# A macaron transformer layer on eight cores: head cut into pieces, softmax sums inverted on 64 partitions, a new order of work with warm-up and filler matmuls

## The chip, the cores and the metric

The kernel runs on one Trainium2 chip (trn2), one program on all 8 of its cores; each core takes one of the eight sequences of the batch, with its own copy of the weights, and the cores exchange nothing. The metric is device time in microseconds (us) of the slowest core. Of each core five engines are spoken of: PE (TensorE, matmuls), DVE (VectorE), ACT (ScalarE), POOL (GpSimd) and SP (SyncE, which here issues all DMAs).

## The reference

The input `x` is (8, 1024, 256). One layer is computed:

```
x = x + 0.5 * ffn(layernorm(x))
x = x + attn(layernorm(x))
x = x + 0.5 * ffn(layernorm(x))
ffn(y)  = (silu(y @ wg.T) * (y @ wu.T)) @ wd.T        # hidden 768, int32 weights / 127
attn(y): q3, k3 = y @ wq, y @ wk  (16 heads of 3);  v = y @ wv  (16 heads of 16)
         scores = q3.k3 * scale + (q3.dir) * (k3.dir)  # causal
         out = softmax(scores) @ v;  attn = out @ wo
```

## The kernel before, in words

**Tiling.** A core's 1024 rows are two chunks of 512 (c = 0, 1), each of four tiles of 128 rows. There are six layernorms (l = 0 to 5: first feed-forward, attention, second feed-forward, each for chunk 0 and 1) and four feed-forward passes (q = 0, 1 before the attention, 2, 3 behind it). The attention of a chunk has four groups of four heads, so eight groups in all (a = 0 to 7).

**Precision.** Feed-forward operands are split into a high and a low part (`x_hi`, `x_lo`, `h_hi`, `h_lo`), multiplied one after the other into the same PSUM bank. The integer weights are cast to `w_hi`; whether a low part of them is needed is found at run time: DVE takes the largest weight (`int_max`), compares it (`above`), PE sums the flags over partitions, DVE writes `flag`, and PE and POOL read it and branch. With these inputs the branch without low weights is taken. Before the branch PE does 18 matmuls of the first three gate and up tiles each; everything else of PE stands behind it.

**A feed-forward pass.** Stats (`ST`, L803), aggregate (`AG`, L809), 1/std on POOL (`RS`, L613 to L616), normalise (`NO`, L816, writes `xn`), transposes on PE (`XT`, L952), copies to `x_hi` (`XC`, L703, ACT) and `x_lo` (`XL`, L824, DVE). Then for m = 0 to 5: gate and up products (`G`, `U`, L902, four matmuls of 512 columns each), the activation (`SI`, L711), product (`HM`, L841), `h_hi` (`HH`, L717, ACT) and `h_lo` (`HL`, L647, POOL). The down projection (`D`) runs tile by tile (i = 0 to 3): for each tile all six m, 12 matmuls of 256 columns, then the residual (`RE`, L849) is added for that tile. Of `D` for any tile the last two matmuls need the last `h_lo`.

**Attention.** `QK` gives q and k of three numbers a head, split into three bf16 parts (`Q0`, `Q1`, `Q2`, `Q3`); SP saves them to DRAM (`SV`) and loads them back as rows (`LD`), 27 rows to a head group. Of each group a first pass of row strips (`MX`, L1002, with mask matmuls L1015) gives scores of which DVE takes row maxima (`MR`, L868); POOL splits the maxima (`MP`), PE and ACT place them into three more rows (`MT`, `MC`). A second pass (`S`) gives the transposed scores, ACT takes exp (`EX`, L749) and PE multiplies with v and a block of ones (`PV`, L1041) into `o_ps`, so that rows of outputs and rows of sums stand side by side, each sum 16 times. ACT copies them out (`O`, L758), SP moves outputs and sums to `o_c` and `sums` (`OM`, L582 and L584, four pairs of DMAs a group), both of 128 partitions by 512. For each half of the channels (kc) DVE inverts `sums` (`RC`, L880), POOL multiplies (`ON`, L679), PE projects (`WO`, L902 with `w_o`) and DVE adds the residual (`WR`, L886).

**Order.** Each engine's queue is in program order; the order is written by a planner (`Plan`, `plan`): every task has an engine, a cost in ns, what it comes after, a rank and the PSUM banks that it takes (seven, plus `o_ps`); the planner plays time forward and takes, whenever an engine is free, the startable task of lowest rank. `RANK` holds the ranks; `MOST` and `HELD` limit how many banks a kind may hold. The planner only sets the order; at run time semaphores decide.

## Time and profile before

| | us |
|---|---|
| median of 3 runs | 257.29 (256.27 to 257.93) |
| the profiled execution, whole time | 256.34 |
| its span on the slowest core (core 2), first to last instruction | 254.2 |
| spans of the eight cores | 251.1 to 254.2 |
| PE busy / DVE busy / ACT busy / POOL busy | 219.9 / 170.6 / 132.7 / 60.5 |

All times within the kernel are us from the start of that span; the whole time of the profiled execution is 2.1 us longer than the span. Busy time of PE is modelled and includes matmuls that stream side by side on different rows of the array. The granted clock (PEclk) is 1.0 at 2.4 GHz and 0.5 at 1.2 GHz.

### The profile page before, as it was taken

To read this page: it belongs to the slowest core of one execution; us is meant where nothing else is said; L and a number is where in the kernel's file an instruction comes from. 1 tells how busy PE (TensorE), PEld (TensorE's weight loads), DVE (VectorE), ACT (ScalarE), POOL (GpSimd) and SP (SyncE) were. 2 spreads that over 40 slices of the span, in tenths; PEclk is the share of its full clock that TensorE was granted. 3 is DMA by queue.
4 is the path that set the end of the run, shared out by engine and by line. 5 is a ranking of instruction groups with operands and counts; after the bars stand their busy time and mean duration, and the time that the engine had idled before them with its cause. 6 is when DMAs were issued, how large, how long until landed. Compare 5 with 4: busy or idle time off the path is not lost.

```text
span 254.2 us, 4228 instructions; the slowest of 8 cores (251.1 to 254.2 us)
## 1 busy us (share of the span) xinstructions
PE 219.9 (87%) x1506; PEld 124.2 (49%) x1506; DVE 170.6 (67%) x351; ACT 132.7 (52%) x255; POOL 60.5 (24%) x91
## 2 busy tenths in 40 slices
PE   0177979997969899999999999999989995979782
PEld 0155769686634444333324433332322683968582
DVE  1796945532797799999999999998500278642411
ACT  2262651551015766687775477778999642043600
POOL 6602661445023111003001200101100037302810
PEclk9999999997988999999858999999999998899957
DMA  5970000043102420110210001001000010020011
GB/s 155 279 201 2 0 4 0 0 139 108 37 0 83 126 72 4 38 46 12 50 26 0 3 3 44 0 0 28 15 23 21 17 26 1 0 85 0 0 41 46
DMA packets 10710, 11.04 MB, mean 43 GB/s; under 512 B 2368, under 2 KB 9152, under 8 KB 10688
## 3 DMA queue, kind: packets, MB, share of 16 engines
q1 hardware_dynamic: 10688, 10.75, 14.9%
q8 instruction: 14, 0.23, 0.4%
q14 instruction: 8, 0.07, 0.1%
HBM read 5.83 MB, written 2.82 MB: 34 GB/s over the span
## 4 chain that ended last, share of the span: by engine, by line
PE 35%; DVE 26%; issue 24%; POOL 9%; DMA 2%; ACT 2%; POOLq 1%; DVEq 0%; ACTq 0%
PE banks L902 18%; DVE maxima L868 11%; PE banks L1002 8%; POOL h_lo L647 6%; DVE maxima_own L868 5%; PE banks L1015 5%; PE o_ps L1041 3%; DVE xn L816 2%; DMA x<-x_in 2%; DVE stats L803 2%; PE banks L952 1%; DVE int_max L767 1%; POOL o_c L679 1%; DVE x_lo L824 1%; POOL rstd L616 1%
## 5 line engine op out<-in xcount | busy, mean ns | idle before, releaser
L749 ACT ACTIVATE probs<-banks 128x512 f32<-128x512 f32 (+1 forms) x160 | 78.6, 616 | 23.4 <-PE banks L1015 13.4
L868 DVE TENSOR_REDUCE maxima<-banks 128x1 f32<-128x512 f32 (+3 forms) x128 | 65.9, 581 | 1.9 <-PE banks L1015 1.4
L902 PE MATMUL banks<-x_hi,w_hi 128*128 128x512 f32 x96 | 39.3, 418 | 4.6 <-DVE x_lo L824 4.6
L1002 PE MATMUL banks<-k_rows,q_rows 27*128 27x512 bf16 (+3 forms) x192 | 39.5, 346 | 2.0 <-ACT probs L749 1.1
L647 POOL TENSOR_TENSOR h_lo<-h_sb,h_hi 128x512 fp32r<-128x512 f32 x24 | 30.4, 1286 | 45.0 <-ACT h_hi L717 45.0
L1041 PE MATMUL o_ps<-probs,v_aug 128*32 128x512 f32 (+3 forms) x384 | 39.7, 506 | 0.3 <-ACT probs L749 0.2
L902 PE MATMUL banks<-x_lo,w_hi 128*128 128x512 f32 x96 | 37.5, 399 | 1.3 <-issue 1.3
L1002 PE MATMUL banks<-q_rows,k_rows 30*128 30x512 bf16 (+3 forms) x192 | 36.1, 342 | 0.6 <-ACT probs L749 0.6
L902 PE MATMUL banks<-w_hi,h_hi 128*128 128x256 f32 x96 | 28.2, 324 | 4.2 <-POOL h_lo L647 2.9
L841 DVE TENSOR_TENSOR h_sb<-act_sb,banks 128x512 f32<-128x512 f32 x24 | 16.1, 682 | 18.5 <-PE banks L902 10.9
L717 ACT CAST h_hi<-h_sb 128x512 fp32r<-128x512 f32 x24 | 14.8, 620 | 25.4 <-DVE h_sb L841 25.4
L902 PE MATMUL banks<-w_hi,h_lo 128*128 128x256 f32 x96 | 27.0, 311 | 0.0
L868 DVE TENSOR_REDUCE maxima_own<-banks 128x1 f32<-128x384 f32 (+2 forms) x64 | 26.1, 481 | 0.4 <-PE banks L1015 0.4
L902 PEld LDWEIGHTS banks<-w_hi,h_hi 128*128 128x128 f32 x96 | 21.3, 222 | 6.0 <-POOL h_lo L647 4.0
L902 PEld LDWEIGHTS banks<-x_hi,w_hi 128*128 128x128 f32 x96 | 19.0, 198 | 10.3 <-DVE x_lo L824 5.6
L849 DVE SCALAR_TENSOR_TENSOR x<-banks,x 128x256 f32<-128x256 f32 x16 | 6.8, 424 | 22.2 <-PE banks L902 22.1
L902 PEld LDWEIGHTS banks<-w_hi,h_lo 128*128 128x128 f32 x96 | 21.3, 222 | 0.1
L1002 PEld LDWEIGHTS banks<-k_rows,q_rows 27*128 27x128 bf16 x192 | 10.5, 92 | 22.1 <-DVE maxima L868 6.7
L902 PEld LDWEIGHTS banks<-x_lo,w_hi 128*128 128x128 f32 x96 | 18.5, 194 | 5.3 <-issue 1.8
L952 PE MATMUL banks<-ident,xn 128*128 128x128 f32 x48 | 8.6, 312 | 13.6 <-DVE xn L816 11.9
L1002 PEld LDWEIGHTS banks<-q_rows,k_rows 30*128 30x128 bf16 x192 | 9.4, 92 | 20.4 <-ACT probs L749 8.4
L1015 PE MATMUL banks<-future,ident_bf 128*128 128x128 bf16 (+1 forms) x96 | 19.4, 254 | 0.0
(77 smaller groups left out, 230.4 us busy)
## 6 DMA issues: line engine op xcount, KB each, us to landing
x<-x_in SPq DMA_DIRECT2D x2, 512.0 KB, 9.0
o_c<-o_t SPq DMA_DIRECT2D x32, 32.0 KB, 1.9
sums<-o_t SPq DMA_DIRECT2D x32, 32.0 KB, 1.9
out<-x SPq DMA_DIRECT2D x4, 256.0 KB, 2.5
q_rows_dram<-qk_parts SPq DMA_DIRECT2D x6, 144.0 KB, 2.3
k_rows_dram<-qk_parts SPq DMA_DIRECT2D x6, 144.0 KB, 2.5
q_rows<-q_rows_dram SPq DMA_DIRECT2D x8, 108.0 KB
k_rows<-k_rows_dram SPq DMA_DIRECT2D x8, 108.0 KB
```

The source lines that it names most:

```text
L647: nc.gpsimd.tensor_tensor(h_lo[:, m, :], h_sb[:, m % 3, :], h_hi[:, m, :], ALU.subtract).then_inc(hlo_done, 1)
L717: nc.scalar.copy(h_hi[:, m, :], h_sb[:, m % 3, :]).then_inc(hhi_done, 1)
L749: nc.scalar.activation(probs[:, unit % PROBS, j, 0:n], bank(("S", a, u, j))[:, 0:n], ACT.Exp).then_inc(exp_done, 1)
L803: nc.vector.bn_stats(stats[:, l % 2, i, :], x[:, l % NCH * TPC + i, :]).then_inc(stats_done, 1)
L841: nc.vector.tensor_tensor(h_sb[:, m % 3, :], act_sb[:, m % 3, :], bank(("U", q, m)), ALU.mult).then_inc(h_done, 1)
L849: nc.vector.scalar_tensor_tensor(out=row, in0=bank(("D", q, i))[:, 0:C], scalar=s, in1=row, op0=ALU.mult, op1=ALU.add).then_inc(res_done, 1)
L868: last = nc.vector.tensor_reduce(to, bank(("MX", a, u, j))[:, o:o + n], AX_X, ALU.max)
L902: op = nc.tensor.matmul(to, stationary, moving, start=(first and k == 0), stop=(last and k == len(ops) - 1))
L952: last = nc.tensor.transpose(bank(key)[:, i * P:(i + 1) * P], xn[l % 2][:, i, kc * P:(kc + 1) * P], ident[:, :])
L1002: op = nc.tensor.matmul(bank(key)[:, o:o + width], stationary, moving, start=(n == 0), stop=last)
L1015: nc.tensor.matmul(blocks[:, masks[0]:masks[-1] + 1:step, :], ident_bf[:, :], repeated(mask, len(masks)), start=False, stop=True).then_inc ...
L1041: last = nc.tensor.matmul(o_ps[ROWS * j:ROWS * (j + 1), f:f + n], v_aug[:, t, g * HPG + j, :], probs[:, (E0[a] + u) % PROBS, j, o:o + n], ...
```

## The change

It rewrites the following, all at once:

- **Head.** The first chunk of x is loaded as four tiles, each weight matrix in three pieces of 128x512 (gate and up piece by piece in turn, then down), with a semaphore each. `int_max` is taken of each piece from the integers as loaded, no longer from `w_hi`, so it waits for no cast. The casts (`HW`) and the waits of PE are by piece. Stats of a tile begin when that tile is there. The flag is reduced ahead of the folding of the small weights (`FOLD`).
- **POOL in the head.** The memsets of `q_rows`, `v_aug` and the masks are one task (`FILL`) that waits until the first normalising is done; `RS` of the second layernorm comes ahead of the branch. The planner starts no `NO` while POOL has a task.
- **Clock.** PE gets 22 matmuls of 128x512 on a constant tile at the very start (`WU`), 6 more behind the first transposes, and nine filler matmuls of 128x256 (`FI`) where the planner finds PE with little work: three and five near the first row strips, one ahead of the last gate products.
- **Halves.** `D` runs m by m: for each m two tasks of four matmuls (tiles 0 and 1, tiles 2 and 3), each pair of tiles sharing one bank, so two banks are held through a pass. `RE`, `V`, `VC`, `WO` and `WR` work on two tiles at once (512 columns).
- **Sums.** `OM` takes one of the 16 equal rows of sums and lays it on 8 partitions of 64 columns; `sums` is now 64 partitions by 64 columns per half of channels. `RC` inverts 64x64. PE spreads the result over 128 partitions by eight matmuls of 64 columns with a 0/1 matrix `spread` (`RB`), which POOL makes once, and DVE multiplies from the PSUM bank (`ON`, now on DVE, 128x512).
- **Rows.** `q_rows`, `k_rows` and their DRAM copies are laid out by chunk, with the heads in an order that makes each row of a load one run of 2048 numbers.
- **Planner.** New ranks, one per pass or chunk, and the exp table's successor is loaded by a task of its own (`TB`) behind the last exp.

The core of the diff:

```diff
+WEIGHTS = tuple((n, j) for j in range(PIECES) for n in range(2)) + tuple((2, j) for j in range(PIECES))
-RANK = {"FFN": (19.9, 19.7, 39.2, 37.2), "DOWN": 3.8, "V": 18.5, "MX": 6.0, "S": 17.1, "PV": 19.2, "WO": 14.2,
+RANK = {"FFN": (28.2, 34.4, 128.5, -12.9), "DOWN": (4.9, 39.4, -41.5, -63.5), "V": (34.4, 21.7), "MX": (-0.7, 7.6),
...
         def possible(key):
+            if key[0] == "NO" and free["gpsimd"] > now:
+                return False
...
                 if not heads:
+                    if (engine == "tensor" and ("BR",) in ready_at and any(kinds.values()) and pick_banks(1)
+                            and recent() < RANK["BUSY"] * self.WINDOW / 100):
+                        key = ("FI", fillers)
...
-    add("gpsimd", ("FILL",), 2800, 0.5, after=[("RS", 0)])
+    add("gpsimd", ("FILL",), 4600, 0.5, after=[("NO", 0, TPC - 1)])
+    add("gpsimd", ("SP",), 1500, 3, after=[("FILL",)])
...
+            for h in range(2):
+                add("tensor", ("D", q, m, h), 475, RANK["FFN"][q] - RANK["DOWN"][q],
+                    after=[("HL", q, m), ("HW", 2, m // 2), ("BR",)], banks=0 if m else 1)
...
-            add("vector", ("RC", c, k), 3270, 1, after=[("OM", b, j) for b in (a - 1, a) for j in range(HPG)])
-            add("gpsimd", ("ON", c, k), 1230, 0.5, after=[("RC", c, k)])
+            add("vector", ("RC", c, k), 480, 1, after=[("OM", b, j) for b in (a - 1, a) for j in range(HPG)])
+            add("tensor", ("RB", c, k), 900, 1, after=[("RC", c, k), ("SP",)], banks=1)
+            add("vector", ("ON", c, k), 610, 0.5, after=[("RB", c, k)], frees=[(("RB", c, k), None)])
...
-                    dve.wait_ge(hi_done, n + 1)
-                    nc.vector.tensor_reduce(int_max[:, n:n + 1], w_hi[:, parts[n]].bitcast(F32), AX_X, ALU.max,
+                    dve.wait_ge(int_loaded[n, j], 16)
+                    nc.vector.tensor_reduce(int_max[:, at:at + 1], piece(w_ints, n, j), AX_XY, ALU.max,
...
-                    sp.dma_start(sums[r:r + HD, g // KC, :],
-                                 o_t[a % 2][ROWS * j + HD:ROWS * j + 2 * HD, :]).then_inc(o_moved[c][g], 16)
+                    r = g % KC * HPG + j
+                    sp.dma_start(sums[r:RS_ROWS:RS_ROWS // BLOCKS, c * KC + g // KC, :],
+                                 o_t[a % 2][ROWS * j + HD:ROWS * j + HD + 1, :].rearrange(
+                                     "p (b n) -> p b n", b=BLOCKS)).then_inc(o_moved[c][g], 16)
...
+                elif kind == "ON":
+                    c, kc = k
+                    dve.wait_ge(inv_spread, c * KC + kc + 1)
+                    nc.vector.tensor_tensor(o_c[:, kc, :], bank(("RB", c, kc)), o_c[:, kc, :],
+                                            ALU.mult).then_inc(on_done, 1)
...
+                elif kind == "RB":
+
+                    c, kc = k
+                    pe.wait_ge(inv_done, c * KC + kc + 1)
+                    pe.wait_ge(spread_set, 1)
+                    for b in range(BLOCKS):
+                        s = slice(b * (CHUNK // BLOCKS), (b + 1) * (CHUNK // BLOCKS))
+                        last = nc.tensor.matmul(bank(key)[:, s], spread[:, b * P:(b + 1) * P],
+                                                sums[:, c * KC + kc, :], start=True, stop=True)
+                    last.then_inc(inv_spread, 1)
```

**Place 1: DVE in the head.** `stats` to `xn` is the first layernorm, `int_max`, `above` and `flag` are the test of the weights, `on_dir` to `ident_q` the folding. Before:

```order
L803 BN_STATS stats<-x 128x6
L767 TENSOR_REDUCE int_max<-w_hi 128x1
L803 BN_STATS stats<-x 128x6
L772 TENSOR_SCALAR above<-int_max 128x3
L803 BN_STATS stats<-x 128x6 x2
L781 TENSOR_TENSOR on_dir<-wk_sb,dirs 128x96
L783 TENSOR_REDUCE on_dir_sum<-on_dir 128x32
L788 TENSOR_TENSOR on_dir<-on_dir_sum,dirs 128x2x16 x3
L791 SCALAR_TENSOR_TENSOR w_qk<-wk_sb,scale_b,on_dir 128x2x48
L794 CAST ident_bf<-ident 128x128
L795 MEMSET ident_q 128x64
L799 CAST ident_q<-ident 128x4x27
```

The `flag` reduction is the next row. After:

```order
L834 TENSOR_REDUCE int_max<-w_f_105 128x1 x4
L894 TENSOR_TENSOR x_lo_65<-banks,x_hi_63 128x512 x2
L834 TENSOR_REDUCE int_max<-w_f_105 128x1 x4
L873 BN_STATS stats<-x 128x6 x4
L839 TENSOR_SCALAR above<-int_max 128x9
L879 BN_AGGR mv<-stats 128x2 x4
L843 TENSOR_REDUCE flag<-o_ps 1x1
L886 TENSOR_SCALAR xn_62<-x,mv,rstd 128x256 x4
L911 TENSOR_TENSOR h_sb<-act_sb,banks 128x512
L848 TENSOR_TENSOR on_dir<-wk_sb,dirs 128x96
```

The eight foldings behind `above` moved past `flag` and past the second normalising, and `above` moved behind all four stats of the second chunk.

**Place 2: DVE in the attention.** `maxima` and `maxima_own` are the row maxima, `sums` the inversion, L886 (L962 after) the residual of the first chunk. Before:

```order
L868 TENSOR_REDUCE maxima_own<-banks 128x1 x14
L880 RECIPROCAL sums<-sums 128x512
L868 TENSOR_REDUCE maxima_own<-banks 128x1 x2
L868 TENSOR_REDUCE maxima<-banks 128x1
L874 TENSOR_TENSOR maxima_all<-maxima,maxima_own 128x16
L868 TENSOR_REDUCE maxima<-banks 128x1 x15
L868 TENSOR_REDUCE maxima_own<-banks 128x1 x4
L880 RECIPROCAL sums<-sums 128x512
L868 TENSOR_REDUCE maxima_own<-banks 128x1 x11
L886 TENSOR_TENSOR x<-banks,x 128x256
L803 BN_STATS stats<-x 128x6
L868 TENSOR_REDUCE maxima_own<-banks 128x1
```

After, the end of the row maxima and what follows them:

```order
L939 TENSOR_REDUCE maxima<-banks 128x1 x15
L939 TENSOR_REDUCE maxima_own<-banks 128x1 x16
L945 TENSOR_TENSOR maxima_all<-maxima,maxima_own 128x16
L962 TENSOR_TENSOR x<-banks,x 128x512
L873 BN_STATS stats<-x 128x6 x2
L962 TENSOR_TENSOR x<-banks,x 128x512
L873 BN_STATS stats<-x 128x6 x2
L879 BN_AGGR mv<-stats 128x2 x4
L886 TENSOR_SCALAR xn_61<-x,mv,rstd 128x256 x4
L894 TENSOR_TENSOR x_lo_65<-banks,x_hi_63 128x512 x2
L951 RECIPROCAL sums<-sums 64x64
L955 TENSOR_TENSOR o_c<-banks,o_c 128x512
```

The residual, stats, normalising and `x_lo` of the first chunk stood between row maxima before; now they stand behind the last of them.

**Place 3: PE in the third feed-forward pass.** `x_hi`, `x_lo` are the last gate and up products, `w_o` the output projection of the second chunk, `h_hi`, `h_lo` the down projection. Before:

```order
L902 MATMUL banks<-x_hi_62,w_hi 128x512
L902 MATMUL banks<-x_lo_64,w_hi 128x512
L902 MATMUL banks<-w_o,o_c 128x256 x8
L902 MATMUL banks<-w_hi,h_hi 128x256
L902 MATMUL banks<-w_hi,h_lo 128x256
```

After:

```order
L1133 MATMUL banks<-sums,spread 128x64 x8
L978 MATMUL banks<-x_hi_63,w_hi 128x512
L978 MATMUL banks<-x_lo_65,w_hi 128x512
L978 MATMUL banks<-x_hi_63,w_hi 128x512
L978 MATMUL banks<-x_lo_65,w_hi 128x512
L1069 MATMUL banks<-w_hi,h_hi 128x256
L1069 MATMUL banks<-w_hi,h_lo 128x256
L1069 MATMUL banks<-w_hi,h_hi 128x256
L1069 MATMUL banks<-w_hi,h_lo 128x256
L978 MATMUL banks<-w_o,o_c 128x256 x8
L1069 MATMUL banks<-w_hi,h_hi 128x256
L1069 MATMUL banks<-w_hi,h_lo 128x256
```

The spreading of the last sums stands ahead of the last up product, and one task of the down projection ahead of the output projection.

## Rows read from the trace of the kernel before

**Rows 1.** The page, part 2: busy tenths and granted clock in 40 slices

```profile
DVE  1796945532797799999999999998500278642411
PEclk9999999997988999999858999999999998899957
```

**Rows 2.** Windows: length, busy (instructions) of PE, PEld, DVE, ACT, POOL, clock, DMA

```profile
120.00:140.00 20.00, 19.77 (x132) 6.80 (x131) 19.74 (x36) 13.04 (x26) 2.12 (x5) 0.74 0.11 26
180.00:200.00 20.00, 19.08 (x177) 6.13 (x173) 3.98 (x2) 19.34 (x43) 1.27 (x1) 1.00 0.06 14
```

**Rows 3.** Timeline of the head: start, duration, engine, line, operation, idle before

```profile
3.28 0.60 SPq L540 DMA_DIRECT2D x<-x_in  x1
...
5.89 1.41 DVE L803 BATCH_NORM_STATS2 stats<-x 128x6 f32<-128x256 f32 x4 [4.75 <-DMA x<-x_in]
...
9.12 1.80 POOL L634 MEMSET v_aug<- 128x2048 f32 x1
9.20 3.24 DVE L816 TENSOR_SCALAR xn<-x,mv,rstd 128x256 f32<-128x256 f32 x4 [1.49 <-POOL rstd L616]
...
17.71 1.05 PE L902 MATMUL banks<-x_hi,w_hi 128*128 128x512 f32 x2
19.84 0.15 DVE L772 TENSOR_SCALAR above<-int_max 128x3 f32<-128x3 f32 x1
22.26 0.14 DVE L776 TENSOR_REDUCE flag<-o_ps 1x1 int32<-1x3 f32 x1
23.49 1.65 PE L902 MATMUL banks<-x_lo,w_hi 128*128 128x512 f32 x6 [1.34 <-issue]
```

**Rows 4.** The page, part 6: DMA issues, KB each, median us to landing

```profile
x<-x_in SPq DMA_DIRECT2D x2, 512.0 KB, 9.0
w_f<-w_down SPq DMA_DIRECT2D x1, 768.0 KB, 12.6
```

**Rows 5.** Timeline, 25 to 69: PE and DVE ahead of the row maxima

```profile
25.21 0.39 PE L902 MATMUL banks<-x_lo,w_hi 128*128 128x512 f32 x1
25.43 0.39 PE L902 MATMUL banks<-x_hi,w_hi 128*128 128x512 f32 x1
26.45 4.09 DVE L816 TENSOR_SCALAR xn<-x,mv,rstd 128x256 f32<-128x256 f32 x4
50.77 3.68 PE L902 MATMUL banks<-w_v,xn_t 128*128 128x256 f32 x16
60.69 0.58 PE L902 MATMUL banks<-w_hi,h_hi 128*128 128x256 f32 x1 [0.73 <-POOL h_lo L647]
68.84 0.67 DVE L868 TENSOR_REDUCE maxima<-banks 128x1 f32<-128x512 f32 x1
```

**Rows 6.** DVE groups, 68.84 to 197.41: count, busy us, mean ns, idle before

```profile
L880 DVE RECIPROCAL sums<-sums 128x512 f32<-128x512 f32 x3 | 10.0, 3349 | 3.1 <-DMA sums<-o_t 3.1
L803 DVE BATCH_NORM_STATS2 stats<-x 128x6 f32<-128x256 f32 x5 | 2.1, 423 | 0.1
```

**Rows 7.** Timeline, 197 to 250: the last two feed-forward passes

```profile
197.41 0.48 PE L902 MATMUL banks<-x_hi,w_hi 128*128 128x512 f32 x1
213.15 5.38 PE L902 MATMUL banks<-w_o,o_c 128*128 128x256 f32 x16 [2.93 <-POOL o_c L679]
218.72 0.28 PE L902 MATMUL banks<-w_hi,h_lo 128*128 128x256 f32 x1
218.84 0.28 PE L902 MATMUL banks<-w_hi,h_hi 128*128 128x256 f32 x1
221.78 1.37 DVE L816 TENSOR_SCALAR xn<-x,mv,rstd 128x256 f32<-128x256 f32 x4
226.81 0.47 PE L902 MATMUL banks<-x_hi,w_hi 128*128 128x512 f32 x1 [1.66 <-DVE x_lo L824]
235.93 6.23 POOL L647 TENSOR_TENSOR h_lo<-h_sb,h_hi 128x512 fp32r<-128x512 f32 x5 [3.27 <-ACT h_hi L717]
249.77 0.42 DVE L849 SCALAR_TENSOR_TENSOR x<-banks,x 128x256 f32<-128x256 f32 x1 [1.18 <-PE banks L902]
```

More of the change, by code:

```diff
@@ L147, in worked, with recent @@
             return at
+        def recent():
+            since = now - self.WINDOW
+            while spans and spans[0][1] < since:
+                spans.pop(0)
+            return sum((min(b, now) - max(a, since)) * f for a, b, f in spans if a < now)
         def possible(key):
+            if key[0] == "NO" and free["gpsimd"] > now:
+                return False
             if out_banks.get(key[0], 0) >= RANK["MOST"].get(key[0], BANKS):
@@ L304, in plan @@
         normed = [("XC", l, k) for k in range(KC)]
[L305 removed]
+        add("tensor", ("QK", c), 1720, RANK["QK"][c], after=normed + [("FOLD",), ("BR",)], banks=1)
         add("scalar", ("Q0", c), 500, 1, after=[("QK", c)])
```

329 lines of the change are left out of this document (195 added, 134 removed), and 3 rows, old and new, of the table RANK.

## The prediction

> **What bounds the kernel now.** I read the page's clock and busy slices first, then windows of 20 us, then the timeline where the windows show a bend, and last the DVE groups of the attention. The kernel falls into five stretches, and each has another limit.
>
> The head, to 23.5: nothing but DMA, the test of the weights and a short chain through DVE. DVE's first normalising takes 3.24 us while POOL clears `v_aug` beside it; the same four instructions take 1.37 late in the kernel, where POOL is idle, and 4.09 where POOL makes `h_lo` [rows 3, 5, 7]. `above` is ready at 19.84, but the `flag` reduction runs at 22.26 because the folding stands between them on DVE, and PE's first matmul behind the branch starts at 23.49 [rows 3]. Then to 68.84, where the row maxima begin without gaps: PE's, with waits for `h_lo` and a spell of the lower clock (0.79 in the slices at 57 to 63) [rows 1, 5]. Then the attention, to 197.41: DVE is busy 19.74 of 20 us at 120 to 140 and PE 19.77, so two engines are full; behind the last row maximum DVE falls to 3.98 of 20 and ACT rises to 19.34 [rows 2]. In 121 to 140 the granted clock falls to 1.2 GHz (slices 8, 5, 8) though PE counts as busy [rows 1]. Last the two feed-forward passes of 29.4 and 27.4 us [rows 7]: PE waits 2.93 for POOL's product behind the second inversion, the `w_o` matmuls then take 5.38 for 16 where 16 of the same size took 3.68 [rows 5, 7], and at the very end the down projection runs for 7.5 us behind the last `h_lo` (235.93 + 6.23 = 242.16 to the residual at 249.77), at the clock of 1.2 GHz (slices 5 and 7 at the end) [rows 1, 7].
>
> The sums are made against the profiled execution: span 254.2, and 2.1 around it, 256.34. The median, 257.29, is 0.95 above.
>
> **The change part by part.**
>
> *Head.* x and the weights are the same bytes in the same order. The down weights, before as after in rows of 1 KB, land 12.6 behind an issue that ends by 3.28, so by 15.9; the first x is there at 5.89, some 5.1 behind its issue at the very start, and with a median of 9.0 over the two loads the second takes some 12.9, so it is there at 16.2 [rows 3, 4]. In the new order `above` waits for four stats of that x (4 x 0.42 [rows 6] = 1.7, to 17.9), `above` 0.15, the sum on PE 0.4, the aggregate 0.4 beside it, `flag` 0.14: 18.9 in place of 22.4. From the flag to PE's matmul it is 23.49 - 22.40 = 1.1 [rows 3], so PE goes on at 20.0 to 20.3. I take **-3.2**. Pieces instead of whole matrices cannot gain more than that, since x sets the end; they can lose (a rival below). The first normalising loses its 1.87 of contention, which pays for the nine pieces of `int_max` standing in the same queue and for nothing else.
>
> The warm-up. PE's first gate products take 1.05 for two matmuls of 512 columns at 17.71, later they start 0.22 to 0.23 apart [rows 3, 5]; that is half the rate, though the clock's slice there says 9 and not 5 [rows 1]. 18 such matmuls from 13.4 on take 7.7 us at the slow rate, to 21.1, and 4.1 at the fast one, to 17.5. So with warming they are ready ahead of the flag; without it they cost some 1.0 us. TensorE: Matmul & The Clock Gate in the Trainium skill (The HAM clock gate) says that the array's default is the throttled state and that activity releases it; by the column of this trace warming would gain nothing and the head would end 1.0 later, by the rule it does its work. The spacing agrees with the rule.
>
> *To the row maxima.* What PE has to do from the first whole new gate product (six matmuls of 0.21 behind 23.49 [rows 3], so 24.75) is 72 products at 0.228 = 16.4, 96 down matmuls at 0.12 [rows 7] = 11.5, two times the transposes at about 1.0, v 3.68 and `QK` as much per column, 1.8: 35.5. It took 44.1, to 68.84 [rows 5]. What made the rest: `xn` beside POOL (4.09 - 1.37 = 2.7 in the second layernorm, somewhat in the third), waits for `h_lo` in front of the down projection of the second pass with the slow clock behind them (about 3.5), and four strips put between the tiles of that projection. The first goes, because `RS` and `NO` now stand ahead of POOL's first `h_lo`. The second goes for the most part, because five of six m are multiplied while POOL makes the next `h_lo`; only m = 5, 8 matmuls, is left behind the last one. I give 1.5 for new waits and 1.0 for the strips: 38.0, so **-6.1**. Bounds: 0 (every wait comes back) to -8.6 (35.5).
>
> *Attention.* From DVE the change takes two inversions of 3.35 and gives two of 64 columns (between 0.15, its shortest instructions, and 3.35 x 64/512 = 0.42) and two products of 0.68; it moves four residuals of 0.42, four stats of 0.42, the aggregate, the normalising of 1.37 and `x_lo` behind the last row maximum, into the stretch where DVE is nearly idle [rows 2, 6, 7]. That is 6.7 - 1.9 + 6.5 = 11.3 us less for DVE. But PE is full as well: it gives its output projection (3.7) and transposes (1.0) to the later stretch, where ACT is full, and gets eight spreading matmuls twice. Such a matmul of 64 columns costs between 0.06 (a quarter of v's 0.23 for 256) and 0.23: 0.5 to 1.8 for eight; I take 0.9. So of the 11.3 us on DVE most only uncovers PE and ACT, and the whole of 68.84 to 197.41, 128.6 us, shortens by what PE's slow spell costs beyond its cover and by gaps. I take **-2.5**, with bounds of -9 (DVE alone was the limit) and +5 (rival 1).
>
> *Third pass*, 197.41 to 226.81, 29.4 us. PE's work: 48 products 10.9, the last of P times v 1.5, spreading 0.9, `w_o` at the full clock 3.7, 48 down matmuls 5.8, transposes 1.0, the wait for `x_lo` 1.66 [rows 5, 7]: 25.5; the chain from residual to `xn` stands beside the down projection, as `w_o` is now ahead of it. With 0.3 for a wait 25.8: **-3.6**. What goes is the inversion of 3.35 [rows 6] and POOL's product behind it, with PE's wait, and the slow clock that follows. Bounds -4 and -1.
>
> *Fourth pass and end.* Up to the last `h_lo` the order is the same: 242.16 - 226.81 = 15.35. Behind it stand 8 matmuls, not the 7.6 us of them that stand there now: 1.0 (at 1.2 GHz 1.7), 0.2, a residual of 512 columns 0.68, and the output's 254.2 - 250.19 = 4.0: 21.5 for 27.4, **-5.9**. Bounds -6.1 and -4.
>
> *Table load, rows, fillers.* The table load at the end of exp stands beside PE's products in both kernels; loads of 27 rows in one run instead of four shorten SP's issue, which is hidden by PE's own order. Nine fillers of 256 columns are 1 to 2 us on PE where it has nothing else. Together 0; if they have no cover, +1.
>
> *Not shown.* PE now waits at each m for `h_lo`, 24 times, and at four places for DMA, DVE and PE in turn; I add **+2.0** (0 to 6).
>
> Sum: -3.2 - 6.1 - 2.5 - 3.6 - 5.9 + 2.0 = -19.3; 256.3 - 19.3 = **237.0 us**, which is 0.92 of the median.
>
> **The rivals.**
>
> 1. *The late output projection holds up the attention.* The first chunk's `w_o` now stands behind the last row strips, and SP may move the outputs of groups 4 to 6 only when it is done, since `o_c` is one buffer; four pairs of DMAs for one group occupy SP for 5 us before the copy of group 6 may reuse its buffer and PE may start group 7. For it: 12 pairs in a row. Against: the copy is due some 7 us later. If `w_o` slips, each us of it is paid: +5, 242.
> 2. *The waits in the feed-forward passes stay*, as `h_lo` comes every 1.25 to 1.29 us from POOL (five in 6.23 [rows 7]) and PE idles between the m's; then half of the first two feed-forward terms is missing, 3.0 + 1.8, and the end keeps its slow clock, 0.7 more, 1 elsewhere: 243.5.
> 3. *The weights come late.* Nine loads of 256 KB have less in each. If they went at the first x's pace (512 KB in 5.1 us), 2304 KB behind 5.9 would end at 28.9 and the flag near 29.7, 10.8 behind my 18.9; PE has its first work to do in any case, so +12.5 at most at the branch: 249.5. DMA: Bandwidth & Descriptors in the Trainium skill (Measured) says to batch loads to 1 MiB or more, which speaks for this rival; the 512 KB x load, whose 5.1 us include its start, and the down load of 1 KB rows by 14.9 [rows 4], speak against it.
> 4. *Slower.* The clock falls to 1.2 GHz through most of the attention. 132 matmuls went through in the window with mean clock 0.74, 177 at 1.00 [rows 2]; a mean of 0.74 is half clock for 0.52 of the window, and 25% fewer matmuls over that is some 0.48 us lost for each us at half clock. Before, 15 us of the attention were so (slices 8, 8 and 8, 5, 8 [rows 1]). With DVE's load gone PE works in shorter, denser bursts of strips and may wait for ACT's banks between them. It decides the sign from 19.3 / 0.48 = 40 us more; at 60 us more it costs 29: 266.
> 5. *It does not do what it says*: warming and fillers leave the clock as it was. Then +1.0 in the head, 0.7 at the end and up to 1.7 in each of two other spells: inside the range of the forecast.
>
> **How the numbers follow.** Forecast with rival 5 inside it 0.57 (232 to 241), rival 1 0.16 (242), rival 2 0.18 (243.5), rival 3 0.05 (249.5), rival 4 0.04 (266). The predicted time is 237.0. The range 230 to 247 leaves out rivals 3 and 4 and a tenth for sizes beyond the bounds. Below 254.7 (1% under the median, about what a measurement of this kernel can tell) lie all but rival 4 and a bit of rival 3: faster 0.94; same 0.02; slower 0.04.
>
> **What would show it.** Right: PE's first matmul behind the branch near 20.2; four `xn` in 1.4 us each time; row maxima without gaps from about 59 and the last near 164; the third pass's first gate product near 185.6; the third pass 26 and the fourth with its end 21.5 us; one slow-clock spell of PE fewer in the attention; inversions of under 0.5. Wrong: DVE's load in the attention shrinking by 11 and its stretch by 11 too would mean that I took PE for fuller than it is; a PE that waits for `o_c` or o_ps at 165 to 180 is rival 1; waits of PE for `h_lo` of more than 2 us a pass are rival 2; a last `int_max` behind 18 is rival 3; half clock over more than 55 us is rival 4.

## The result, and the profile after

The changed kernel takes 248.41 us (median of 4 runs, 246.29 to 250.39), the kernel before took 257.08 beside it: 0.966 of it, 95% interval 0.961 to 0.972. So it is faster, but by 8.7 us and not by 20; 248.4 lies outside the range of 230 to 247. The profiled execution took 248.39 with a span of 246.2 on core 6. In a few executions cores of one die ran at a clock of 0.80 to 0.86 and the time was some 10 to 20 us longer; they are left out of the medians, mean clocks and shares below.

The head came as predicted. Timeline of the changed kernel, DVE and PE:

```profile
7.91 1.38 DVE L886 TENSOR_SCALAR xn<-x,mv,rstd 128x256 f32<-128x256 f32 x4 [0.52 <-POOL rstd L675]
...
14.58 0.40 PE L978 MATMUL banks<-x_lo,w_hi 128*128 128x512 f32 x1
14.82 0.63 PE L978 MATMUL banks<-x_hi,w_hi 128*128 128x512 f32 x2
...
18.48 0.16 DVE L839 TENSOR_SCALAR above<-int_max 128x9 f32<-128x9 f32 x1
18.93 0.15 DVE L843 TENSOR_REDUCE flag<-o_ps 1x1 int32<-1x9 f32 x1
20.14 1.65 PE L978 MATMUL banks<-x_lo,w_hi 128*128 128x512 f32 x6 [0.34 <-issue]
```

`xn` takes 1.38 in place of 3.24, the first products start 0.23 apart, and PE goes on behind the branch at 20.14 in place of 23.49 [rows 3]. So did the end. Timeline of PE and DVE ahead of the third pass and in it, then the chain that ended last:

```profile
193.92 2.00 PE L1133 MATMUL banks<-sums,spread 64*128 64x64 f32 x16
195.95 0.69 DVE L955 TENSOR_TENSOR o_c<-banks,o_c 128x512 f32<-128x512 f32 x1 [3.12 <-PE banks L1133]
199.03 0.48 PE L978 MATMUL banks<-x_hi,w_hi 128*128 128x512 f32 x1
...
214.29 3.62 PE L978 MATMUL banks<-w_o,o_c 128*128 128x256 f32 x16
```

```profile
225.61 11.27 PE banks L978 x48
236.88 5.29 PE banks L1069 x44
242.17 0.02 issue
242.19 0.69 DVE x L920
```

The third pass is 26.6 us (199.03 to 225.61), the fourth with its end 20.6 (to 246.2); `w_o` takes 3.62 without a wait, where it took 5.38 behind a wait of 2.93 [rows 7].

What did not come is the stretch between. The page's slices and the windows of the same core:

```profile
DVE  4697735428839756599899899999433215755242
PEclk9999999999579655799999999999999999999999
```

```profile
61.00:81.00 20.00, 19.02 (x105) 10.33 (x107) 14.63 (x37) 6.94 (x11) 3.16 (x9) 0.74 0.19 51
81.00:101.00 20.00, 19.56 (x116) 6.45 (x115) 12.65 (x31) 7.43 (x16) 1.00 (x4) 0.51 0.13 40
101.00:121.00 20.00, 19.84 (x189) 8.67 (x186) 17.86 (x37) 12.18 (x26) 2.00 (x8) 0.98 0.07 15
120.00:140.00 20.00, 19.41 (x175) 7.37 (x176) 19.54 (x39) 15.50 (x32) 1.47 (x6) 1.00 0.07 16
180.00:200.00 20.00, 19.26 (x169) 8.26 (x168) 5.73 (x15) 18.66 (x42) 1.21 (x2) 1.00 0.10 22
```

From 81 to 101 the granted clock is 0.51, that is 1.2 GHz almost throughout, while PE counts as 98% busy: 116 matmuls go through, 189 in the next 20 us. The spell at 121 to 140 that stood in the rows of before (0.74 [rows 2]) is gone on this core (core 2 has one from about 113 to 130), those at the end for the most part too [rows 1]; a longer one has come in the first 40 us of the attention. How that stretch begins, in PE's timeline and in DVE's:

```profile
60.10 0.37 PE L1100 MATMUL banks<-k_rows,q_rows 27*128 27x512 bf16 x1 [1.20 <-DMA k_rows<-k_rows_dram]
...
60.47 0.49 PE L1038 MATMUL banks<-warming 128*128 128x256 bf16 x3
61.50 0.62 PE L1100 MATMUL banks<-k_rows,q_rows 27*128 27x512 bf16 x7 [0.54 <-DMA k_rows<-k_rows_dram]
```

```profile
58.70 1.26 DVE L939 TENSOR_REDUCE maxima<-banks 128x1 f32<-128x512 f32 x2
60.67 0.69 DVE L939 TENSOR_REDUCE maxima<-banks 128x1 f32<-128x512 f32 x1 [0.71 <-PE banks L1113]
...
62.56 3.67 DVE L939 TENSOR_REDUCE maxima<-banks 128x1 f32<-128x512 f32 x10
```

The first maximum is there at 58.70, ten us before 68.84 [rows 5]; then PE waits 1.20 and 0.54 us for row loads, and three of the fillers stand behind the longer wait, not in it.

The cores differ, and that is the key. The changed kernel run once more (r_after), spans and mean clocks of its eight cores:

```profile
core 0: 235.7 us, clock 0.982
core 1: 246.6 us, clock 0.928
core 2: 240.0 us, clock 0.961
core 3: 235.9 us, clock 0.982
core 4: 236.8 us, clock 0.983
core 5: 242.8 us, clock 0.948
core 6: 243.2 us, clock 0.948
core 7: 238.3 us, clock 0.975
```

Windows of its core 3, then of its core 1:

```profile
61.00:81.00 20.00, 19.41 (x125) 10.86 (x124) 16.54 (x42) 8.53 (x14) 3.16 (x9) 0.85 0.24 66
81.00:101.00 20.00, 19.97 (x190) 7.77 (x190) 19.25 (x42) 13.33 (x29) 2.01 (x8) 1.00 0.11 32
...
121.00:161.00 40.00, 38.97 (x353) 13.76 (x352) 36.89 (x77) 31.13 (x65) 2.01 (x8) 1.00 0.02 5
```

```profile
61.00:81.00 20.00, 19.27 (x107) 10.34 (x107) 14.38 (x38) 7.06 (x11) 3.16 (x9) 0.74 0.21 59
81.00:101.00 20.00, 20.00 (x160) 7.38 (x162) 16.67 (x39) 11.12 (x24) 2.01 (x8) 0.83 0.12 36
101.00:121.00 20.00, 20.00 (x173) 8.12 (x165) 17.54 (x36) 11.63 (x24) 1.00 (x4) 0.87 0.06 15
121.00:161.00 40.00, 39.35 (x323) 13.02 (x319) 33.43 (x68) 27.63 (x56) 2.01 (x8) 0.85 0.02 6
```

Both start the maxima at 58.2 and both take some 47.3 us from the first product of the third pass to the end; that product starts at 188.42 on core 3 and at 199.38 on core 1. Within a kernel the span of a core follows its mean granted clock on a straight line, which I use from here on: fitted over all its cores and runs with a clock over 0.90, the standard deviation from it is 0.6 to 1.2 us, 1.7 for the kernel before. At 0.95 the kernel before takes 252.4 and the changed one 242.7. Over the cores of 42 executions the kernel before has clocks of 0.928 to 0.966, every core much alike; the changed one has 0.92 to 0.99. It is the slowest of eight draws that counts.

### The profile page after: what moved, and what is told of

It is laid out like the page before. It is cut to its first block and busy times, and to the rows that moved or that the text cites. A ratio compares the mean times of both kernels' runs of the same rounds, so it can differ in the third digit from the quotient of the medians.

```text
span 246.2 us, 4434 instructions; the slowest of 8 cores (242.5 to 246.2 us)
## 1 busy us (share of the span) xinstructions
PE 230.7 (94%) x1599; PEld 130.0 (53%) x1607; DVE 159.6 (65%) x353; ACT 133.2 (54%) x258; POOL 56.5 (23%) x88
## 5 line engine op out<-in xcount | busy, mean ns | idle before, releaser
L1149 PE MATMUL o_ps<-probs,v_aug 128*32 128x512 f32 (+3 forms) x384 | 41.2, 520 | 0.2
L978 PE MATMUL banks<-x_hi,w_hi 128*128 128x512 f32 x96 | 38.1, 404 | 3.2 <-DVE x_lo L894 3.2
L1100 PE MATMUL banks<-k_rows,q_rows 27*128 27x512 bf16 (+3 forms) x192 | 37.3, 358 | 2.6 <-DMA k_rows<-k_rows_dram 1.7
L1100 PE MATMUL banks<-q_rows,k_rows 30*128 30x512 bf16 (+3 forms) x192 | 33.2, 343 | 1.0 <-DVE x_lo L894 0.7
L780 ACT CAST h_hi<-h_sb 128x512 fp32r<-128x512 f32 x24 | 14.7, 619 | 19.9 <-DVE h_sb L911 19.7
L1069 PE MATMUL banks<-w_hi,h_hi 128*128 128x256 f32 x96 | 24.2, 290 | 0.0
L1069 PE MATMUL banks<-w_hi,h_lo 128*128 128x256 f32 x96 | 23.5, 282 | 0.0
L1069 PEld LDWEIGHTS banks<-w_hi,h_hi 128*128 128x128 f32 x96 | 18.3, 191 | 1.5 <-POOL h_lo L708 0.5
L1069 PEld LDWEIGHTS banks<-w_hi,h_lo 128*128 128x128 f32 x96 | 18.3, 191 | 0.3
L774 ACT ACTIVATE act_sb<-banks 128x512 f32<-128x512 f32 x24 | 13.9, 596 | 8.2 <-PE banks L978 8.2
L1113 PE MATMUL banks<-past,ident_bf 128*128 128x128 bf16 (+1 forms) x96 | 17.8, 254 | 0.0
```

Of the source, the lines that this page charges most:

```text
L774: nc.scalar.activation(act_sb[:, m % 3, :], bank(("G", q, m)), f, scale=s).then_inc(act_done, 1)
L780: nc.scalar.copy(h_hi[:, m, :], h_sb[:, m % 3, :]).then_inc(hhi_done, 1)
L978: op = nc.tensor.matmul(to, stationary, moving, start=(first and k == 0), stop=(last and k == len(ops) - 1))
L1069: last = nc.tensor.matmul(to[:, i % 2 * C:(i % 2 + 1) * C], stationary, moving, start=(m == 0 and n == 0 and i == 2 * h), stop=(m == MH - ...
L1100: op = nc.tensor.matmul(bank(key)[:, o:o + width], stationary, moving, start=(n == 0), stop=last)
L1113: nc.tensor.matmul(blocks[:, masks[0]:masks[-1] + 1:step, :], ident_bf[:, :], repeated(mask, len(masks)), start=False, stop=True).then_inc ...
```

## The experiments

A row a kernel; "at 0.95" is the fitted line there, "kept" the share of cores, over all its executions, with a mean clock of 0.975 or more. A row without a ratio has none with an interval.

| run | median, us | ratio to before (95%) | at 0.95, us | mean clock | kept |
|---|---|---|---|---|---|
| changed kernel, first measurement | 248.4 | 0.966 (0.961 to 0.972) | 242.8 | 0.955 | 0.28 |
| r_after | 248.8 | 0.966 (0.959 to 0.972) | 242.6 | 0.962 | 0.46 |
| e1_no_fillers | 250.6 | | 243.1 | 0.945 | 0.12 |
| e2_gap | 245.3 | 0.943 (0.936 to 0.950) | 243.7 | 0.975 | 0.50 |
| r_gap | 246.2 | | 243.3 | 0.971 | 0.56 |
| e3_keep256 | 248.9 | 0.960 (0.954 to 0.966) | 246.6 | 0.976 | 0.60 |
| e4_keep512 | 252.4 | 0.966 (0.958 to 0.975) | 250.9 | 0.985 | 0.82 |
| e5_keep128 | 257.5 | | 248.4 | 0.953 | 0.28 |
| e6_old_inversion | 273.4 | | 256.4 | 0.903 | 0 |
| e7_no_warming | 252.8 | | 245.4 | 0.955 | 0.25 |
| e8_fill_early | 248.8 and 251.5 | | 243.9 | 0.952 | 0.12 |
| e9_v_late | 250.3 | 0.975 (0.963 to 0.987) | 243.8 | 0.955 | 0.09 |
| x0_zero_keys | 249.3 | 0.968 (0.960 to 0.976) | 242.5 | 0.964 | 0.38 |
| x1_half_maxima | 246.7 | 0.955 (0.946 to 0.964) | 242.7 | 0.961 | 0.31 |
| x2_less_pv | 259.2 | | 241.4 | 0.912 | 0 |
| e10_few256 | 246.4 | 0.955 (0.947 to 0.962) | 244.6 | 0.969 | 0.38 |
| e11_few512 | 247.7 | | 244.7 | 0.973 | 0.62 |
| e12_two_patches | 247.4 | | 245.9 | 0.972 | 0.48 |
| e13_two_short | 246.0 | 0.957 (0.953 to 0.961) | 244.7 | 0.978 | 0.56 |

The kernel before took 257.0 to 258.6 on these chips.

**The changed kernel again.**

> The changed kernel itself, unedited, on the chip of the other runs of this call, so that they can be set against it: 0.9663 (0.9608 to 0.9717) of the kernel before by its first measurement, so 0.961 to 0.972. Theory A: the span of a core goes with its mean granted clock, near 235 us at 0.985 or more and near 244 to 246 at 0.94, so the slowest core sets the time. Rival B: spans and clocks of the cores are not related.

As theory A has it: the rows above.

**Fillers taken out.**

```diff
-                    nc.tensor.matmul(bank(key)[:, 0:C], warming[:, 0:P], warming[:, 0:C], start=True, stop=True)
+                    pass
```

> The nine filler matmuls are left out, the order is otherwise that of the changed kernel. In its trace the granted clock is 0.50 from 61 to 71 us and from 82 to 101 us; eight of the nine fillers stand at 60.5 and 63.7 to 65.0. Theory A (the missing 12 us against the prediction are TensorE at 1.2 GHz in the first 40 us of the attention, and the nine fillers are too few and stand beside the waits, not in them): without them nothing gets worse, 247 to 249.5 us, and the trace shows the same two spells of half clock. Rival B (the fillers do their work and the stretch is long for another reason): the spells get longer by 5 us or more and the time rises by 2 us or more, above 250.5.

250.6 against the kernel before at 258.6 (0.969), at 0.95 clock 243.1 against 242.6 to 242.8. That is a little above the range given, and just above the 250.5 that rival B named. At equal clock the nine fillers cost nothing that this can tell. Whether they help the clock is open: without them the mean clock is 0.945 in place of 0.955 and 0.962, and between 55 and 75 us the eight profiled cores stand at half clock for 7.3 us on the mean, against 3.8 and 4.7 in the two traces of the changed kernel. Behind 75 us it is 12 us, against 21 and 10.

**Fillers in the two waits.** Ahead of the wait for the rows of heads 0 and 1:

```diff
+                    gap = {0: 6, 1: 4}.get(j, 0) if (kind, a, u) == ("MX", 0, 0) else 0
+                    for _ in range(gap):
+                        nc.tensor.matmul(bank(key), warming[:, 0:P], warming[:, :], start=True, stop=True)
                     if kind == "MX" and u == 0:
                         pe.wait_ge(rows_loaded[a // NG][j], LOADED)
```

> Ten full-height filler matmuls of 512 columns are added in the two waits for the k rows (1.20 us at 58.9 and 0.54 us at 61.0): six ahead of the third strip's wait, four ahead of the fourth's. At 0.21 us each they take 1.26 and 0.84 us where TensorE waits for a DMA anyway. Theory A: the first spell of half clock (61 to 71) shrinks or goes, XT3, QK and the first v run at 2.4 GHz, worth 2.5 to 4 us; the second spell, which stands among strips, stays: 244 to 246.5 us. Rival B: the clock follows the waits and is not their cause; no change or up to 0.5 us slower, 248 to 249.

> The kernel with ten fillers of 512 columns in the two waits for the k rows, a second time, as the measure of the two runs beside it and to see whether it beats the changed kernel: 0.9431 of before by its first measurement (0.9358 to 0.9504), against 0.9656 and 0.9663 for the changed kernel. Theory A: 0.938 to 0.952, no interval that reaches 0.960; cores without a spell at 233.5 to 235.5 us. Rival: the first measurement was luck with the cores, 0.955 to 0.965.

245.3 and, a second time, 246.2, which is 0.954 of the kernel before beside it: between theory A and the rival of the repetition, and without an interval. The spell at 61 to 70 is gone on all sixteen profiled cores; a later one, from 75 or 80 us on, is left on ten of them. This is the fastest version found: twice below the changed kernel, the second time by little more than 1%.

**Fillers at the strips.** As above and, for the first four groups (six in e5), ahead of each bunch of strips:

```diff
+                    if a < NG and previous[0] not in ("S", "MX"):
+                        nc.tensor.matmul(bank(key)[:, 0:256], warming[:, 0:P], warming[:, 0:256], start=True, stop=True)
```

> As the run before, and a full-height matmul of 256 columns ahead of each bunch of row strips of the first four groups (some 35 of them, 0.11 us each at full clock, 3.9 us). Theory A: they are activity that the strips of 27 to 30 rows are not; the spell from 82 to 101 goes for the most part, the granted clock is 1.00 from 61 to 101 with at most 5 us of 0.50, and the time is 237 to 242. Rival B: the stretch is bound by DVE, the row loads or the banks; the fillers are 4 us of more work, and the time is 248 to 252.

> As the run before with 512 columns in each (0.21 us, some 7.5 us in all). Theory A: the clock stays at 1.00 through 61 to 101; the 3.7 us of more work cost 0 to 3 us beside the kernel with 256 columns if that kept its clock, and gain if it did not: 238 to 243. Rival B: 251 to 256.

> The ten fillers in the two waits for the k rows stay, and a full-height matmul of only 128 columns (0.055 us at full clock) stands ahead of each bunch of row strips of the first six groups; with 256 columns over four groups the cores that kept their clock took 238.7 to 240 us, 4 us more than the 235 to 236 of the changed kernel's cores that kept theirs, and one core of eight fell at 110 us, behind the fillers' end. Theory A, if 128 columns are activity enough: seven or eight cores at 0.985 or more with spans of 236 to 239, the time 239 to 242 (0.93 to 0.94 of before). If they are too few: the spell from 75 us on comes back in half of the cores and the time is 245 to 248 (0.95 to 0.96). Rival B (the fillers of 256 columns cost as much as the clock gave, whatever the clock): 0.955 to 0.965.

There turned out to be 40 of them, 77 in e5. With 256 columns no profiled core falls at 75 us, and cores at 0.996 and more take 237.5 to 239.0; with 512, 0.82 of the cores keep their clock. But the lines carried to full clock lie 3.9 and 7.6 us above the gap version's (233.8), for 40 x 0.107 = 4.3 and 40 x 0.213 = 8.5 us of filler: PE's work is paid at nine tenths. And in every execution one to four cores of eight still fall (in the profiled ones from 110 us on), and make the time. So theory A was right on the clock and wrong on the time: 248.9 and 252.4 are what rival B had. With 128 columns the cores fall nearly as before, and pay besides; 257.5 lies above all that I had expected.

**Load put back on DVE.** Two reciprocals of 128x256 ahead of each inversion:

```diff
+                    for n in range(2):
+                        dve.wait_ge(spare_set, (c * KC + kc) * 2 + n + 1)
+                        nc.vector.reciprocal(spare[:, :], spare[:, :]).then_inc(spare_set, 1)
```

> Each of the four inversions of 64x64 gets two reciprocals of 128x256 ahead of it on DVE, whose values nobody reads: together the 3.35 us of one old inversion, everything else unchanged. Theory (DVE is the bound only while the row maxima last, and PE is full beside it; behind the last maximum the inversion is on the path): +3.3 us for the last one, ahead of the third pass, and 0 to 1.5 each for the other three, so +4 to +7 us to the changed kernel. Rival (DVE alone sets the attention): +3.3 for each that stands among the maxima, +9 to +12. Rival (a later inversion only fills DVE's idle time): under +3.

273.4 us, 24.6 more than the changed kernel on that chip. The added reciprocals in its trace, 14.0 us in all, and the spreadings there; then the spreadings of the changed kernel:

```profile
L956 DVE RECIPROCAL spare<-spare 128x256 f32<-128x256 f32 x8 | 14.0, 1752 | 4.3 <-issue 4.2
L1139 PE MATMUL banks<-sums,spread 64*128 64x64 f32 x64 | 11.3, 348 | 11.8 <-issue 6.3 <-DVE maxima_own L942 3.1 <-ACT probs L815 2.4
```

```profile
L1133 PE MATMUL banks<-sums,spread 64*128 64x64 f32 x64 | 8.0, 275 | 0.0
```

At 0.93, where both kernels have cores (of this one only two), the lines are 260.3 and 246.4: +13.9, the whole of it. I had expected 4 to 7; the rival had 9 to 12. But it is not DVE's load that is paid. The reciprocals stand behind the wait for the sums and ahead of the inversion, and PE's next work in its queue is the spreading, which needs it: PE sits idle for 11.8 us ahead of the spreadings, and for 0.0 in the changed kernel. So in this order every us by which an inversion ends later is one of PE's. The other 11 us are clock: it is at 0.90 on the mean, with spells near 60 to 70, 80 to 90, 115 to 135 and 145 to 155 on most profiled cores and two shorter ones in the last passes, and five of them read 0.81 over the last 15 to 30 us.

**Less work.** With keys at zero as the measure, then one of these:

```diff
+                        if a >= NG and u in (1, 2):
+                            n = n // 2
                         last = nc.vector.tensor_reduce(to, bank(("MX", a, u, j))[:, o:o + n], AX_X, ALU.max)
```

```diff
+                    cut = c == 1 and u in (1, 2)
                     for t, f, n, o in EXPS[c][u][0]:
-                        for j in range(HPG):
+                        if cut:
+                            n = 32
+                        for j in (range(1) if cut else range(HPG)):
```

> The key half of w_qk is cleared in place of being folded, so that all scores are zero but for the masks and every sum stays finite whatever is left out later; the instructions are the same but for that one of 128x96. It is the measure for the two runs beside it. Each core's span should lie on the line that the cores of the changed kernel make, some 235 us at a mean granted clock of 0.985, 238 at 0.975, 243 at 0.948 and 246.6 at 0.928, within 1 us. A rival: zeros change the clock itself, all cores at 0.99.

> With keys at zero, and 32 of the second chunk's row maxima (units 1 and 2, four heads, four groups) read half of their 512 columns: DVE is relieved of 32 x 0.27 = 8.6 us where it counts as 98% busy. At equal clock, against the run with zero keys: DVE alone the bound, -7 to -8.6 us; PE as full as DVE (my prediction's reading), -0.5 to -3; each engine waits for the other in turn (what the added inversions and the added fillers, both paid in full, suggest), -2 to -5.

> With keys at zero, and the products of P and v of the second chunk's units 1 and 2 (8 units of four matmuls of 512 columns side by side, some 0.9 us a unit at full clock) cut to one matmul of 32 columns each: PE is relieved of 6.5 to 7 us. At equal clock, against the run with zero keys: PE alone the bound, -6 to -7 us; DVE the bound, 0 to -2; in turn, -2 to -5. The clock may fall more often, as these are full-height matmuls.

Zero keys change nothing (242.5 at 0.95). Taking 8.6 us from DVE changes nothing either at equal clock (242.7); its lower median goes with which cores fell. That fits the prediction's reading that DVE is covered by PE. But taking 7 us of full-height matmuls from PE gives next to nothing at equal clock either (246.7 against 246.5 at 0.93, where its cores lie; the 1.1 us at 0.95 hangs on the slope), so PE alone does not set the time, and what paces this stretch at equal clock is open. It lowers the mean clock from 0.964 to 0.912: the kernel with less work for PE is 9.9 us slower. The page's clock line of that kernel:

```profile
PEclk9979999997598599995568599579999579999999
```

**Real work as filler.** In the planner:

```diff
-            add("tensor", ("V", c, h), 1720, RANK["V"][c], after=normed + [("BR",)], banks=1)
+            late = [("PV", h, 0)] if c else []
+            add("tensor", ("V", c, h), 1720, -5.0 if c else RANK["V"][c], after=normed + [("BR",)] + late, banks=1)
```

> The ten fillers in the two waits for the k rows stay, the nine others too, and the planner gives the two v projections of the second chunk (8 full-height matmuls of 256 columns each, 0.95 to 1.9 us) out later: the first behind the first product of P and v of group 0, the second behind that of group 1, in place of 64 to 67 us. They are activity that costs nothing, as it has to be done anyway. Theory A: the spell from 75 us on is cut in more cores than by the ten fillers alone (there 16 of 32 cores kept 0.975 or more), 240 to 244 us, 0.930 to 0.943 of before. Rival: the spells only move to another place and the new order has waits of its own, 245 to 250.

The rival holds: spells now begin at 70 us on every core, where v had stood, and again at 110 to 115 on six of eight. Nothing is gained; but it shows that the spells move when full-height work is moved.

**Fillers in one stretch, then in two.** As e3 but for the condition:

```diff
-                    if a < NG and previous[0] not in ("S", "MX"):
+                    if (kind, a, u, j) in early and previous[0] not in ("S", "MX"):
```

with `early` the tasks from the last v projection to the second product of P and v (e10, 20 fillers), to the first (e11, e13, 11 of them), and from the first to the third product of group 2 (e12, e13, 9 more).

> As the run before, and a full-height filler of 256 columns ahead of each bunch of strips in one stretch only, from the second chunk's last v projection (67 us by the plan) to the second product of P and v (82 us): 20 of them, 2.1 us at full clock. Theory A1 (the spell hangs on that stretch): nearly all cores at 0.975 or more, spans 236 to 238, time 239 to 242, 0.925 to 0.94 of before. Theory A2 (the whole attention is short of full-height work, and a spell held off in one stretch comes in the next): spells begin at 85 to 110 us, and the time is 245 to 249, as with forty such fillers.

> As the run before, but 512 columns and only to the first product of P and v (75 us by the plan): 11 fillers, 2.3 us at full clock. A1: as above, 239 to 242 us. If the spell is decided between the first and the second product of P and v, it comes as often as without them, and the time is 2 us over the gap fillers' own.

> The gap fillers, 20 fillers of 256 columns from 67 to 82 us of the plan, and 9 more from the first to the third product of P and v of group 2 (95 to 103 us by the plan, some 96 to 109 in the trace), 1.0 us at full clock. If the stretch around the first spreading is the only weak one left: seven or eight cores at 0.985 or more, spans 236.5 to 239, time 239.5 to 242, 0.93 to 0.94 of before. If the spell moves on: cores that fall at 115 to 140 us, time 246 to 250, 0.955 to 0.97.

> As the run before, but the first patch ends at the first product of P and v (11 fillers in place of 20, 1.2 us less 0.1 each). If 11 of 256 columns hold the first spell off as 11 of 512 did: 0.9 us less than the run before, 239 to 241. If not: half of the cores fall at 75 to 85 us again, time 245 to 248.

A2 holds: held off at 75, the spell comes at about 110, on four of the eight profiled cores of e10 and five of e11's. Windows of e10's core 4:

```profile
81.00:101.00 20.00, 19.79 (x191) 7.93 (x190) 17.75 (x39) 11.93 (x26) 2.00 (x8) 1.00 0.09 26
101.00:121.00 20.00, 19.67 (x143) 7.61 (x142) 15.62 (x33) 10.23 (x21) 1.00 (x4) 0.73 0.07 15
121.00:141.00 20.00, 19.57 (x150) 6.77 (x151) 15.35 (x32) 12.74 (x26) 1.00 (x4) 0.76 0.04 8
```

With the second patch it comes at about 110 all the same, on all eight profiled cores of e12 and five of e13's. Both missed 239 to 242, and e12's 247.4 is what I had put down for a spell that moves on; e13 is the steadiest (245.4 to 246.3), at 246.0 no better than the gap version.

**The head.** Without warming and without POOL's wait:

```diff
-                    for _ in range(WARMING[n]):
-                        nc.tensor.matmul(o_ps[:, :], warming[:, 0:P], warming[:, :], start=True, stop=True)
+                    pass
```

```diff
-                    pool.wait_ge(xn_done, TPC)
```

> The 28 warming matmuls of 512 columns in the head are left out, and nothing else. The prediction gave them 1.0 us: without them the first gate products start 0.43 us apart in place of 0.23, and 18 of them from 14.3 on take 7.7 us, so that they end near 22 and TensorE goes behind the branch at 21 to 22 in place of 19.4 to 20.3. A rival: the clock is at its full level before there is anything to do, as the clock's column shows for the kernel before, the spacing is 0.23 from the start, and the branch stays where it is.

> POOL's clearing of q_rows, v_aug and the masks no longer waits for the first normalising. It then runs beside the four xn, as in the kernel before, and they take some 3.2 us again in place of 1.38. Theory (the flag is set by the second x load and by the weights, so the first gate products have 4 us to spare): TensorE's first matmul behind the branch stays at 20.1 to 20.5 and the time within 0.5 us of the changed kernel. Rival (the start of the products sets the head): +1.5 to +2 at the branch and in the end.

Core 0 of the kernel without warming, PE's timeline:

```profile
14.59 0.63 PE L978 MATMUL banks<-x_lo,w_hi 128*128 128x512 f32 x1
15.02 1.05 PE L978 MATMUL banks<-x_hi,w_hi 128*128 128x512 f32 x2
...
20.75 1.63 PE L978 MATMUL banks<-x_lo,w_hi 128*128 128x512 f32 x6 [0.39 <-issue]
```

The first products start 0.43 apart until 17.5, and the branch is passed at 20.75 where core 0 of r_after passes it at 19.40. Core 0 is early there; over the eight cores the mean is 21.0 against 19.9: 1.1 for the term of 1.0. The line at 0.95 is 2.8 higher; where the rest comes from is open. Core 0 of the kernel without POOL's wait:

```profile
8.19 4.66 DVE L885 TENSOR_SCALAR xn<-x,mv,rstd 128x256 f32<-128x256 f32 x4 [0.17 <-POOL rstd L675]
...
20.46 0.15 DVE L842 TENSOR_REDUCE flag<-o_ps 1x1 int32<-1x9 f32 x1
...
21.67 1.65 PE L977 MATMUL banks<-x_lo,w_hi 128*128 128x512 f32 x6 [0.36 <-issue]
```

My theory fell, the rival holds at the branch: +2.3 us on this core (21.67 against 19.40) and +2.7 on the mean of the eight (22.6 against 19.9), as the other `int_max` pieces and `above` queue behind `xn` on DVE. In the end 1.3 us of it are left at a clock of 0.95 (243.9 against 242.6).

## Why the prediction was wrong

The step that failed is the attention, "-2.5" for 128.6 us, with the clock in it; the other terms of the sum held, most of them closely.

- **Head, -3.2:** right; 20.14 for "20.0 to 20.3". That the contention ending "pays for the nine pieces of `int_max` standing in the same queue and for nothing else" undersold it: without it PE is 2.7 us later at the branch (e8). Warming 1.0: 1.1.
- **To the row maxima, -6.1:** the first maximum at 58.70 for "about 59", but not "without gaps": PE waits 1.20 and 0.54 us for row loads that I had left out, and the maxima run on only from 62.56. That loads of 27 rows in one run would "shorten SP's issue" was wrong: SP takes 0.73 us for most of them, and took 0.74 before.
- **Attention.** Predicted 59.5 to 185.6, 126.1 us. On core 3 of r_after, at a mean clock of 0.982, it is 58.2 to 188.4, 130.2 us; on the profiled core 58.7 to 199.0, 140.3. So there are two misses. The smaller, 4.1 us, I put down to work: a spreading takes 2.00 us and not 0.9, and three of them stand here where I had counted two, so 6.0 us in place of 1.8. The bounds of 0.5 to 1.8 rest on a slip: v's 0.23 is one record of the trace, and a matmul of this kind has two (`w_o` is x8 in the order of instructions and x16 in the timeline [rows 7]). Eight spreading matmuls are 16 records, 1.0 to 3.7 us by the same bounds, and 2.00 lies inside. No run makes the spreading cheaper, so this share is argued. The bigger, 10.1 us, is the clock. It is what rival 4 is about, to which I gave 0.04 and a sign, more than 55 us of half clock, that did not come (31 us on the profiled core); what was wrong is that I priced the forecast itself as if the spells of before would shrink. Before had a mean clock of 0.942 on its profiled core, 29 us of half clock in 254; I let those at 60, 214 and 245 go, some 14 us, which is a mean of 0.97. The profiled core came to 0.936.
- **In one line:** the span predicted was 234.9 (237.0 less 2.1). The changed kernel's line gives 239 at 0.97, so 4 is work, and 246 at 0.936, so 7 is clock. Each us at half clock costs 0.38 to 0.41 us by the lines of its two measurements (189 and 202 us for a clock of 1.0 less, 492 us of half clock), not 0.48. And the clock gave nothing back against the kernel before: the 8.7 us gained are work, as the lines are 9.7 apart at 0.95.
- **The slowest of eight.** In the kernel before every core had the same spells, and one core stood for all. In the changed one a core that keeps its clock takes what was predicted (235.7 us at 0.982), and three of eight did in that execution; but time is the slowest core's, and all eight have to.
- **Third pass, -3.6:** 26.6 for 25.8, with a spreading of 2.00 for 0.9 in it. **Fourth pass and end, -5.9:** 20.6 for 21.5. **New waits, +2.0:** none in these two passes.
- **DVE and PE both full:** half right. Relief of DVE gives nothing (x1), as I had argued; but relief of PE gives next to nothing at equal clock too (x2), so no engine alone is the bound. That a later inversion is paid in full and loses clock on top (e6) comes from PE waiting for it at the spreading, a path that the prediction did not have; in the kernel before PE had no spreading there, so e6 does not say what the old inversion cost.
- **Rivals:** 1 (late `w_o`) and 3 (late weights) did not come; 2 (waits in the feed-forward passes) neither. The 12.5 of rival 3 does not follow from the 10.8 that stands before it. 5 may be true of the nine fillers (e1), but not of warming (e7).

That the clock is what separates the cores is shown: same program, same work, a straight line. That a PE which counts as busy can lose it is shown by the windows. That it hangs on full-height matmuls is borne out by taking some away (x2: slower by 9.9), moving some (e9) and adding some (e2 to e4); but no run adds narrow matmuls of the same length, so their height is not told apart from the mere amount of work, and those of e2 close a wait besides. Nor does the content of a stretch decide it alone: 34 of the 116 matmuls at 81 to 101 are masks, on 128 rows like the fillers, and the same order of work keeps 1.00 there on core 3 of r_after. Which part of the change brought the spell forward is not settled: the maxima begin ten us earlier in front of the row loads, and the order of strips is new; neither was undone alone, nor were the halves and the new place of the output projection, whose worth is read from the stretches only. Whether all eight cores can be held for less than it gives is open too; eight arrangements of fillers did not.

## What to carry to other kernels

Where a stretch is made of narrow matmuls, count PE's full-height work in it apart from its busy time, and price the clock there as a term of its own, both ways: cutting or moving full-height work can cost more than it saves. Look at all eight cores of a kernel: a spell that only some cores have still sets the time, and the fit of span over granted clock tells work from clock within about 1 us. Put fillers into a wait that the trace shows: the ten there cost 0.6 to 1.0 us at equal clock and gave back more, while those among the strips were paid at nine tenths. And before making a step of a chain longer or shorter, look which engine's queue has the next step of it as its next work.

## What the runs showed of the hardware

- PE at 98% busy ran at half clock for 20 us on row strips of 27 to 30 rows with masks and some products of P and v between them (116 matmuls in 20 us against 189). TensorE: Matmul & The Clock Gate in the Trainium skill (HAM oscillation) ties the fall to PE's idle time in waits for DMA that are longer than any in this stretch. The longest here is 1.20 us; filling it removed the first spell, which agrees in kind, but the longer spell stands where the profile shows hardly a gap.
- The same page of the Trainium skill (What's actually happening) says that the monitor runs freely and is not reset when a kernel starts. That eight cores fall at different times in one program would fit it, but no run here tests it.
- Eight fp32 matmuls with 64 rows and 64 columns took 2.00 us (16 in the records, 0.125 apart), while v's 16 records of 256 columns took 3.68 [rows 5]: a quarter of the columns took more than half of the time. Each of the 16 has a weight load beside it, 0.19 us in the records; whether that is the reason is not shown.
- Four `xn` of 128x256 took 1.38 us alone and 4.66 to 5.71 on the eight cores beside two POOL memsets, which took their 1.80 each as ever. SBUF — State Buffer in the Trainium skill (Terms) says that DVE and GpSimd share a port pair as an exclusive lock, and the loser is blocked; the trace agrees, with DVE the one that waits.
